# First batch's attention scores from whole fp32 queries and keys, with the queries masked for each head

## The edit

For batch 0 only, the split, its stores and the loads of the stacks are left out. GpSimd multiplies 128 columns of a query tile by the head mask, giving four masked copies for each unit in a ring of four, and TensorE multiplies these by the whole keys in fp32. Whole queries and keys and the ring lie where the stacked keys of batch 1 come later. VectorE takes one of GpSimd's two rotary operations for batch 0. The global scores and the first values move behind the first units, weights are placed in steps 0 to 8 instead of 1 to 4 and before, the loads of the later weights to check move from ScalarE's queue to SyncE's, eight instead of four weight chunks are saved in the stage, and the flag of the weight check is gathered in step 15 instead of 14.

```diff
         stage_a = sb("stage_a", [P, SLOTS, SLOT], at=a_at)
         stage_b = sb("stage_b", [P, 6, SLOT], at=b_at + 2 * NF * SEQ * 4)
+        ks_at = used[0]
         Ks = sb("Ks", [P, PAIRS, SEQ], F32R)
+        q_first = sb("q_first", [P, NF, SEQ], at=ks_at)
+        k_first = sb("k_first", [P, NF, SEQ], at=ks_at + NF * SEQ * 4)
+        q_masks = sb("q_masks", [P, MASKED_RING, UH, P], at=ks_at + 2 * NF * SEQ * 4)
         Qs = sb("Qs", [P, PAIRS, 2, P], F32R)
         Sm = sb("Sm", [P, SM_RING, UH, COLS])
-        pt_at = used[0]
         PT = sb("PT", [P, 2, 2, UH, P])
...
                         if n in (9, 11, 12, 13):
                             save_split(1, n // 12, int(n in (11, 13)))
-                        if n == 2:
-                            sp.dma_start(out_w[:, :, :], outT).then_inc(out_loaded, 16)
-                            load_x1(0)
-                        if n == 4:
-                            sp.dma_start(scales[:, :, :], ffn_s).then_inc(attn_loaded, 16)
-                            sp.dma_start(s3[:, :], s3row.broadcast_to([P, EMB])).then_inc(attn_loaded, 16)
+                        if n == 8:
+                            for m in OTHERS[:EARLY]:
+                                save_weights(m)
                         if n == 12:
                             load_x(2)
-                        if n >= 14:
-                            save_weights(OTHERS[2 * n - 28])
-                            save_weights(OTHERS[2 * n - 27])
                 if has_q(r):
                     load_first_stacks(r + 2)
...
-            for kind in range(2):
-                save_split(0, 0, kind)
-            for kind in range(2):
-                save_split(0, 1, kind)
-            for f in range(NF):
-                load_queries(0, 0, f)
-                load_keys(0, f)
             load_x(1)
+            sp.dma_start(out_w[:, :, :], outT).then_inc(out_loaded, 16)
+            load_x1(0)
+            sp.wait_ge(low_summed, SLOTS // 2)
+            sp.wait_ge(w_placed, 4)
+            for j in range(NH // 2):
+                sp.dma_start(stage_a[:, 2 * j:2 * j + 2, :].rearrange("p s c -> p (s c)"),
+                             ffn_w[:, W_H2 + 2 * j * SLOT:W_H2 + 2 * (j + 1) * SLOT]).then_inc(h2_staged[j], 16)
+            sp.dma_start(stage_b[:, 4:6, :].rearrange("p s c -> p (s c)"), ffn_w[:, W_DN:W_DN + 2 * SLOT])\
+                .then_inc(dn_staged, 16)
+            sp.dma_start(scales[:, :, :], ffn_s).then_inc(attn_loaded, 16)
+            sp.dma_start(s3[:, :], s3row.broadcast_to([P, EMB])).then_inc(attn_loaded, 16)
             beside_attention(-1)
-            for n in OTHERS[4:]:
+            for n in OTHERS[EARLY:]:
                 save_weights(n)
...
+                    pe.wait_ge(rot_done, 2 * NF)
                 pe.wait_ge(kg_done, b + 1)
                 for i in range(2):
                     for f in range(NF):
                         col = (i * NF + f) * HPT * NGLOB
-                        mm = nc.tensor.matmul(MISC[:, col:col + HPT * NGLOB], q[:, f, (i + 2) * P:(i + 3) * P],
...
             def scores(a, n):
                 i, g = n // GROUPS, n % GROUPS
-                if g % 2 == 0:
-                    pe.wait_ge(q_stacked[g // 2], 32 * (NT * a + i + 1))
+                if g % 2 == 0 and a:
+                    pe.wait_ge(q_stacked[g // 2], 32 * (NT * (a - 1) + i + 1))
                     if i == 0:
-                        pe.wait_ge(k_stacked[g // 2], 16 * (a + 1))
-                if a == 0 and n == 0:
+                        pe.wait_ge(k_stacked[g // 2], 16 * a)
+                if a == 1 and n == 0:
                     pe.wait_ge(q_zeroed, 2)
+                if a == 0:
+                    pe.wait_ge(q_masked, n + 1)
+                    if g % 2 == 0 and i == 0:
+                        pe.wait_ge(rope_done, g + 2)
                 if n:
                     pe.wait_ge(s_free, HALVES * a + 2 * n)
                 elif a:
                     pe.wait_ge(mul_done, GATED * a - 2)
-                else:
-                    pe.wait_ge(rot_done, 2 * NF)
                 lo = 0 if i else P
                 for half in range(2):
                     for c2 in range(2):
                         pair = g * UH // 2 + c2
-                        mm = nc.tensor.matmul(bank[2 + half][:, c2 * KEYS + lo:(c2 + 1) * KEYS],
-                                              Qs[:, pair, half, :],
-                                              Ks[:, pair, i * P + lo - P:(i + 1) * P], start=True, stop=True)
+                        keys = slice(i * P + lo - P, (i + 1) * P)
+                        if a:
+                            lhsT, rhs = Qs[:, pair, half, :], Ks[:, pair, keys]
+                        else:
+                            lhsT, rhs = q_masks[:, n % MASKED_RING, 2 * c2 + half, :], k_first[:, g // 2, keys]
+                        mm = nc.tensor.matmul(bank[2 + half][:, c2 * KEYS + lo:(c2 + 1) * KEYS], lhsT, rhs,
+                                              start=True, stop=True)
                     mm.then_inc(s_done, 1)
...
             for n in range(2 * NF):
                 qk_projection(-2, n)
             v_projection(-2)
-            global_scores(-2)
-            values_of_first(-2)
             for n in range(KNOWN):
+                if n == 2:
+                    global_scores(-2)
+                if n == 3:
+                    values_of_first(-2)
                 if n == KNOWN - 1:
                     pe.wait_ge(low_found, 1)
...
+                        check_weights(3)
+                    if r == -1 and n == 9:
                         check_weights(CHECKS - 1)
-                    if r == -1 and n == 13:
+                    if r == -1 and n == 12:
                         check_weights(CHECKS)
                 if with_q:
...
             act.dma_start(stage_b[:, 0:4, :].rearrange("p s c -> p (s c)"), ffn_w[:, W_UP:W_H1]).then_inc(up_staged, 16)
             keep_xnT(-2, 0)
             keep_xnT(-2, 1)
-            split_hi(-2, 0)
-            split_hi(-2, 1)
             check_weights(0)
-            split_hi(-2, 2)
             check_weights(1)
-            split_hi(-2, 3)
             keep_v(-2)
             check_weights(2)
-            check_weights(3)
             beside_attention(-1)
...
-                dst = (q, k)[n % 2][:, n // 2, :]
+                dst = (q_of, k_of)[n % 2](b)[:, n // 2, :]
                 dve.wait_ge(qk_done, 2 * NF * b + n + 1)
                 if n >= 2:
                     dve.wait_ge(rope_done, 2 * NF * b + n - 1)
                 nc.vector.tensor_tensor(dst, qk_bank(b, n)[:, :], cos_sin[:, 0, :], ALU.mult).then_inc(cos_done, 1)
                 nc.vector.stream_shuffle(rot[:, n % 2, :], qk_bank(b, n)[:, :], [p ^ 1 for p in range(32)])\
                     .then_inc(rot_done, 1)
+                if b == 0:
+                    dve.wait_ge(rot_done, n + 1)
+                    nc.vector.tensor_tensor(rot[:, n % 2, :], rot[:, n % 2, :], cos_sin[:, 1, :], ALU.mult)\
+                        .then_inc(sin_done, 1)
...
                 a, b, with_a, with_q, with_f = r + 1, r + 2, has_a(r), has_q(r), r >= 0
                 for n in range(STEPS):
                     nq = n if r >= 0 else n - SHIFT
-                    if r == -1 and n == 14:
+                    if r == -1 and n == KNOWN - 1:
                         low_bits()
...
                             global_keys(b)
                         if n == UNITS:
                             take_global_min(b)
+                    if r == -1 and n == 1:
+                        global_keys(0)
+                    if r == -1 and n == 2:
+                        keep_global_scores(0)
+                        take_global_min(0)
+                    if r == -1 and n == 3:
+                        keep_vg(0)
                     if r == -1 and 1 <= n - 4 < SLOTS:
                         look_at_late(n - 4)
                     if r == -1 and n == KNOWN - 1:
...
             for n in range(2 * NF):
                 rotary(0, n)
-                if n:
-                    split_lo(0, n - 1)
-            global_keys(0)
-            split_lo(0, 2 * NF - 1)
-            keep_global_scores(0)
-            take_global_min(0)
-            keep_vg(0)
             dve.wait_ge(msk_loaded, 16)
             beside_attention(-1)
...
             def rotary(b, n):
-                dst = (q, k)[n % 2][:, n // 2, :]
-                pool.wait_ge(rot_done, 2 * NF * b + n + 1)
-                nc.gpsimd.tensor_tensor(rot[:, n % 2, :], rot[:, n % 2, :], cos_sin[:, 1, :], ALU.mult)\
-                    .then_inc(sin_done, 1)
+                dst = (q_of, k_of)[n % 2](b)[:, n // 2, :]
+                if b:
+                    pool.wait_ge(rot_done, 2 * NF * b + n + 1)
+                    nc.gpsimd.tensor_tensor(rot[:, n % 2, :], rot[:, n % 2, :], cos_sin[:, 1, :], ALU.mult)\
+                        .then_inc(sin_done, 1)
                 pool.wait_ge(sin_done, 2 * NF * b + n + 1)
```

(96 more changed lines are left out.)

## The computation

```python
# x: (8, 512, 256); 16 heads of 16
x = x + attention(layernorm(x))
#   q, k, v = split(x @ qkv_w.T); rotary on q and k
#   scores = q k^T * 16**-0.5, masked: j <= i and (same block of 64, or i or j < 4, or |i-j| <= 128)
#   out = softmax(scores) v @ out_w.T
x = x + ffn(layernorm(x))
#   h = silu(y w1 * s1) * (y w2 * s2)     ternary weights, 256 -> 1024
#   h = gelu(h h1 * s3); h = gelu(h h2 * s4)        1024 -> 1024
#   out = h w3 * s5                                 1024 -> 256
```

## Baseline

| | |
|---|---|
| time, median of 3 runs | 1135.43 us (1133.87 to 1138.61) |
| profiled execution: time, span | 1138.62 us, 1136.8 us |
| TensorE (PE) busy | 1077.8 us, 95% of the span |
| VectorE (DVE) busy | 638.8 us, 56% |
| ScalarE (ACT) busy | 717.5 us, 63% |
| GpSimd (POOL) busy | 473.4 us, 42% |
| PE's share of the chain that ended last | 78% |

### Profiler output for the unedited kernel

How to read it: one execution, slowest core, us unless ns; L and a number is a source line. 1 busy time by engine, 2 the same in 40 slices (tenths; PEclk the granted TensorE clock), 3 DMA queues, 4 the chain that set the end, 5 groups by cost and what they waited for, 6 DMA issues and landing times.

```text
span 1136.8 us, 21541 instructions
## 1 busy us (share of the span) xinstructions
PE 1077.8 (95%) x7538; PEld 887.7 (78%) x7538; DVE 638.8 (56%) x1986; ACT 717.5 (63%) x1774; POOL 473.4 (42%) x656
## 2 busy tenths in 40 slices
PE   4676899999999999999999999999999999999997
PEld 2455787879778897888878797788978888888886
DVE  4586457555665465654575556654656544555312
ACT  2555458585586576685585865865766855966422
POOL 6444246254282254533362542822544332422433
PEclk9586999999999999999999999999999999999999
DMA  9946867953565554726556535655547265432540
GB/s 377 315 167 222 259 206 221 287 146 120 182 223 148 160 184 131 242 84 203 165 167 188 151 119 176 227 145 165 179 130 225 84 201 167 122 103 70 173 128 20
DMA packets 120380, 198.53 MB, mean 175 GB/s; under 512 B 7632, under 2 KB 71376, under 8 KB 119248
## 3 DMA queue, kind: packets, MB, share of 16 engines
q1 hardware_dynamic: 119120, 185.60, 52.5%
q10 hardware_dynamic: 1152, 11.53, 2.6%
HBM read 155.16 MB, written 49.28 MB: 180 GB/s over the span
## 4 chain that ended last, share of the span: by engine, by line
PE 78%; ACT 9%; DVE 5%; POOL 3%; issue 3%; DMA 1%; SPq 0%; POOLq 0%; ACTq 0%; DVEq 0%
PE bank L731 35%; PE bank L701 11%; PE bank L755 4%; PE bank L592 4%; PE bank L635 4%; PE bank L529 4%; PE bank L604 3%; PE bank L612 3%; ACT Sm L887 3%; PE bank L557 2%; PE bank L660 2%; POOL a_lo L1370 2%; DVE Sm L1101 2%; ACT L907 2%; ACT a_hi L908 2%
## 5 line engine op out<-in xcount | busy, mean ns | idle before, releaser
L887 ACT ACTIVATE Sm<-Sm,smin 128x260 f32<-128x260 f32 (+2 forms) x512 | 241.4, 473 | 174.5 <-DVE smin L1101 173.9
L731 PE MATMUL bank<-b_hi,W 128*128 128x512 f32 x512 | 214.1, 418 | 0.2 <-POOL b_lo L1370 0.2
L731 PE MATMUL bank<-a_hi,W 128*128 128x512 f32 x512 | 208.1, 406 | 0.1
L731 PE MATMUL bank<-b_lo,W 128*128 128x512 f32 x512 | 201.4, 393 | 0.0
L731 PE MATMUL bank<-a_lo,W 128*128 128x512 f32 x512 | 200.9, 392 | 0.0
L1120 DVE COPY PT<-bank 128x512 f32<-128x512 f32 x128 | 87.9, 687 | 129.5 <-PE bank L635 120.6
L701 PE MATMUL bank<-x_hi,W 128*128 128x256 f32 x512 | 124.9, 286 | 0.0
L701 PE MATMUL bank<-x_lo,W 128*128 128x256 f32 x512 | 123.4, 283 | 0.0
L1379 POOL TENSOR_TENSOR a_lo<-a_act,a_hi 128x256 fp32r<-128x256 f32 x128 | 94.3, 740 | 61.8 <-ACT a_hi L952 61.7
L1370 POOL TENSOR_TENSOR a_lo<-a_act,a_hi 128x512 fp32r<-128x512 f32 x64 | 81.0, 1291 | 82.0 <-ACT a_hi L908 82.0
L1101 DVE CUSTOM_DVE_ANT_0 Sm<-bank,msk,gmin 128x256 f32<-128x256 f32 x256 | 108.3, 479 | 8.0 <-PE bank L592 8.0
(11 more groups left out here) (114 smaller groups left out, 2159.3 us busy)
## 6 DMA issues: line engine op xcount, KB each, us to landing
W<-w_scratch SPq DMA_DIRECT2D x168, 512.0 KB, 4.1
qk_scratch<-split SPq DMA_DIRECT2D x60, 512.0 KB, 4.0
Qs<-qk_scratch SPq DMA_DIRECT2D x128, 128.0 KB, 4.4
Ks<-qk_scratch SPq DMA_DIRECT2D x16, 1024.0 KB, 8.4
w_scratch<-in_ffn_w SPq DMA_DIRECT2D x22, 512.0 KB, 7.3
x_in<-in_x SPq DMA_DIRECT2D x8, 512.0 KB, 7.6
stage_a<-in_ffn_w ACTq DMA_DIRECT2D x2, 2048.0 KB, 11.2
stage_a<-in_ffn_w ACTq DMA_DIRECT2D x4, 1024.0 KB, 7.4
```

The lines of the kernel that those rows point to most:

```text
L731: mm = nc.tensor.matmul(bank[n % 2][:, :], lhsT.bitcast(F32) if general else lhsT, rhs, start=(kk == 0 and part == 0), stop=(kk == NH - 1 ...
L887: ex = nc.scalar.activation(row, row, ACT.Exp, bias=smin[:, r, c:c + 1], scale=-1.0, accum_out=rowsum[:, i % 2, col:col + 1])
```

## Timing with the edit

The kernel now needs 1.6% less time.

The changed kernel takes 1118.3 us (1117.6 to 1120.17) against 1134.65 us for the kernel before: a ratio of 0.9843, 95% interval 0.9821 to 0.9865. In its profiled execution the span is 1118.4 us, 18.4 less. The first lines are of the page after: span, busy times, TensorE's granted clock in 40 slices.

What follows compares the result with a forecast made beforehand. It took the opening before 134.24 us to be bound by batch 0's scores waiting for the way through DRAM, no engine being full. 25 us gained less 10 charged gave 15 us off, rounds unchanged: 1120 us, range 1109 to 1133.

Steps and rivals of the forecast that it cites:

- the 16 us forecast for unit 1: Opening: with no stacks to wait for, the first unit of scores starts at about 25 us instead of 41.23, 16 earlier.
- 10 us for TensorE and the masks: Batch 0's scores: about 0.8 us a unit charged for the twelve wide units, for fp32 products and masks.
- The term of the stalls: Opening, behind the first unit: the 6.91 us query load and about half of a 4.30 us transfer go, 9 us.
- A query load of 6.91 us: Ahead of the fifth unit, which stands behind this load until 51.74 us: all 6.91 us go.
- half of a 4.30 us transfer at about 93 us: Opening, at about 93 us: about half of the 4.30 us that fall behind this transfer go.
- The term of the fp32 products: TensorE, batch 0's scores: a unit takes 1.72 us instead of 0.85, 0.87 more at full clock, double at clock 0.53.
- The masks: GpSimd, batch 0: sixteen masks at 1.6 us each, the size of a rotary add; most of this hides.
- The way it could have ended slower: Opening: 7.7 us a unit from unit 5, unit 16 at 125 us, weight saves 20 us more: 1155 us; slower 0.07.

## Looking back

### Why the prediction was right, and which of its terms were not

**The main cause is the shorter way to the first scores.** Before, batch 0's split queries and keys went to DRAM and back, and the first unit of scores started at 41.23 us. With whole queries and keys, masked by GpSimd, it starts at 24.08 us, right behind the value projection, and the feed-forward part starts 17.35 us earlier. With the way through DRAM kept and the engines' new order of work made, the time stayed as before (ratio 0.9994, 0.9981 to 1.0008); with the scores changed and the loads, weight saves, checks and flag left as before, the ratio was 0.9896, and the feed-forward part started 14.61 us earlier. The prediction said 25 us for the first unit and 16 us of gain there; it was 17.15.

What the 17.15 us consist of, the lines of the kernel before show, first ScalarE's, then TensorE's:

```profile
28.26 0.63 ACT L860 ACTIVATE split_first<-k 128x512 fp32r<-128x512 f32 x1 [0.61 <-POOL k L1307]
28.79 0.25 ACT L874 COPY v_even<-bank 128x128 f32<-128x128 f32 x1
...
29.26 3.78 PE L557 MATMUL bank<-qkv_w,xnT 128*128 128x256 f32 x8 [7.55 <-ACT v_odd L874]
32.84 1.75 PE L540 MATMUL bank<-Kg,q 128*128 128x32 f32 x8
34.97 1.97 PE L567 MATMUL bank<-qkv_w,xnG 128*64 128x256 f32 x4 [0.38 <-DVE Gs_next L1067]
```

For 7.55 us TensorE stood idle in the middle of the value projection, for copies of values that ScalarE made only behind its last split. The global scores and first values then took from 32.84 to 36.94 us, and for 4.29 us more TensorE stood idle for the stacks. Without the split and the stacks both waits are gone. The 4.1 us in between are not saved but moved behind the first units, so the 16 us forecast for unit 1 came out with the help of work that the prediction had not counted there. The new scores in the old order were not run.

**The sum held by luck: beside the gain at the first unit, two terms were both too large and cancelled.** The prediction took 9 us for stalls that end and charged 10 us for TensorE and the masks, a net loss of 1 us. Measured, everything behind the first unit gained 0.2 us: 17.35 less 17.15.

**The term of the stalls failed.** A query load of 6.91 us in the chain of waits was counted whole. TensorE had stood idle for it only 2.99 us, as the load ran beside the units in front. And the change had put the first global scores and values between units 2 and 4; before, they ran ahead of unit 1, while the stacks were on their way. Units 1 to 5 take 13.30 us instead of 10.51. These two lines from the changed kernel's timeline of TensorE, with the waits in brackets, are what moved there:

```profile
28.46 1.05 PE L554 MATMUL bank<-Kg,q_first 128*128 128x32 f32 x8 [1.41 <-DVE Kg L1068]
...
32.72 1.97 PE L581 MATMUL bank<-qkv_w,xnG 128*64 128x256 f32 x4 [0.98 <-DVE Gs_next L1075]
```

Together with the waits they take 5.41 us (1.05 + 1.41 + 1.97 + 0.98). The prediction gave this move no term. The rest of the stalls, half of a 4.30 us transfer at about 93 us, was not too large: that transfer was a store of batch 1's split, for which ScalarE waited 5.05 us before its next split, and TensorE behind ScalarE 3.15 us at 99.83. In the changed kernel none of ScalarE's splits waits for a store.

**The term of the fp32 products was mis-sized, in two ways.** The prediction put 0.87 us more on a unit at full clock, from 0.85 us for a unit in fp32r. The row that the 0.85 us come from, at 72 us, was at the low one of the clock's two levels. The two windows of the kernel before around such units show it by the clock, 0.50 and 1.00 (1.2 and 2.4 GHz), third column from the right:

```profile
71.70:73.00 1.30, 1.30 (x7) 1.21 (x6) 0.13 (x1) 0.00 (x0) 0.00 (x0) 0.50 0.00 0
115.00:116.00 1.00, 1.00 (x11) 0.97 (x11) 0.91 (x3) 0.00 (x0) 0.00 (x0) 1.00 0.00 0
```

At 115.07 us a unit in fp32r was followed by the next work after 0.58 us (115.65 - 115.07); in the changed kernel a unit in fp32 took 1.83 us so counted (99.98 - 98.15, at a clock of 1.00), 3.2 times as long and with eight matmul instructions instead of four. The Trainium skill, FP8 and Floating Point Precision, section TensorE Precision Notes, says that true fp32 takes four passes through the array; a factor of four in time is not what the trace shows for these units, but 3.2. By busy time fp32 costs TensorE 14.86 us in the stage, more than the charge. But only 3.9 us of it reach the end, where the prediction charged 10: with products in fp32r on the same chip the kernel took 1116.28 us instead of 1120.14. With fp32r products TensorE waits longer for ScalarE (6.2 us instead of 1.3 ahead of the second transposes) and its clock is lower (0.80 instead of 0.91); both take back part of the difference. TensorE's price was there, but TensorE is probably not alone in setting the pace of a unit: in the changed kernel VectorE was busy 17.96 us of the 20 from 40 to 60 us. No run made VectorE's part shorter.

**The masks are free, as forecast.** The prediction took 1.6 us a mask and thought them mostly hidden behind other engines. GpSimd had time for them; with twelve of the sixteen left out the ratio was 0.9875 (0.9856 to 0.9895), no better than the 0.9843 of the whole change.

**A gain that the prediction did not see** came from the weight check. Units 5 to 16 were 2.56 us shorter, although their products cost TensorE more. With loads, saves, checks and flag put back, these units took 63.68 us (37.21 to 100.89) against 63.33 before: no gain is left. A 3.1 us wait of VectorE for ScalarE's last check, which held up the next batch's global scores and through them TensorE, is in both of those kernels and gone in the changed one. Gathering the flag of the check one step later is enough for that: with this and the way through DRAM kept, TensorE waited 0.38 us at that place, where it had been 4.07 before.

**The way it could have ended slower did not come.** The prediction supposed 7.7 us a unit for masks and slow products in one chain, and 20 us more from early weight saves; 9.9 us later at unit 16 and these 20 us would make 1165 us, not the 1155 that it gave. Units 5 to 16 go at 5.52 us each (60.77 / 11), before at 5.76 (63.33 / 11). Between 40 and 60 us the granted clock was 0.91 instead of the 0.53 of the kernel before, and the earlier weight saves cost the rounds nothing (1001.6 us behind the start of the feed-forward part, before 1002.6).

### What to carry to other kernels

A step that every later step hangs on can be worth most of its time, here 17 us of start: ask what the first instruction of a stage really needs, and give it that without a way through DRAM, even if it costs an engine with slack more work. A length in the chain of waits is not yet a gain; take the idle time of the waiting engine, and charge what is moved into the freed time. Before a duration of TensorE is used as a price, read the granted clock of that very stretch.

### What was not expected of the hardware

TensorE's granted clock differed between the two kernels in the same stretch. Between 40 and 60 us it was 0.53 in the kernel before, where TensorE had been idle 4.29 us ahead of 41.23 and 2.99 us ahead of 51.74, and 0.91 in the changed kernel. There it fell too, to 0.64 between 43 and 45 us behind 2.94 us of idle time, but was at 1.00 from 48 to 56 us. With half as many matmul instructions for the scores it was lower, 0.80 against 0.91 from 24 to 102 us. In that run a unit in fp32r took 1.20 us at 43.85, where the clock was 0.50, and 0.71 us at 74.80, where it was 1.00, so that cheaper products on TensorE gave back part of their gain. A mask on GpSimd took 1.03 us for 128x512 elements where a rotary add of that size took 1.27, and up to 2.10 us at other times; the cause was not looked into.
